# Attention A's test for values that are no numbers on ScalarE, and new orders on all engines

**Trace summary.** The page is one execution under the profiler, slowest core; times in us unless marked ns, Lnnn a source line. Parts: engine busy times, 40 slices in busy tenths (PEclk is TensorE's granted clock), DMA queues, the critical chain, the costliest instruction groups (busy, mean ns, idle before and its releaser), DMA issues. The chain is left out here.

```text
span 910.5 us, 31202 instructions
## 1 busy us (share of the span) xinstructions
PE 800.2 (88%) x11121; PEld 575.5 (63%) x11121; DVE 788.3 (87%) x2486; ACT 629.4 (69%) x1484; POOL 510.8 (56%) x922
## 2 busy tenths in 40 slices
PE   3778999998999998999999999999999998997764
PEld 1445666666666766666666766666666676665642
DVE  5667899998999989999999999999999999997642
ACT  2546777777777776777777777777778777765531
POOL 4234465665666655655666655666666665654431
PEclk9989999999999999999999999999999999998766
DMA  2000000000011110000011110000001111000000
GB/s 59 20 18 18 19 18 20 13 21 22 22 25 24 26 24 13 21 23 23 22 25 24 25 25 19 18 22 23 21 23 25 25 25 25 13 16 23 7 6 12
DMA packets 59290, 19.36 MB, mean 21 GB/s; under 512 B 40896, under 2 KB 59136, under 8 KB 59136
## 3 DMA queue, kind: packets, MB, share of 16 engines
q1 hardware_dynamic: 58560, 17.10, 8.0%
q10 hardware_dynamic: 576, 0.26, 0.1%
HBM read 5.27 MB, written 4.19 MB: 10 GB/s over the span
## 5 line engine op out<-in xcount | busy, mean ns | idle before, releaser
L445 POOL TENSOR_TENSOR f_hs<-f_h,h_inv 128x704 f32<-128x704 f32 x64 | 88.7, 1386 | 113.5 <-DVE h_inv L907 113.5
L453 POOL TENSOR_TENSOR f_hq<-f_hr,h_short 128x352 f32<-128x352 f32 x128 | 102.5, 811 | 58.3 <-DVE f_hr L745 58.2
L1079 PEld LDWEIGHTS ps_x<-wd_t,f_ht 128*128 128x128 f32 x768 | 106.5, 202 | 27.7 <-issue 12.4
L1079 PE MATMUL ps_x<-wd_t,f_ht 128*128 128x128 f32 x768 | 117.4, 292 | 4.1 <-ACT f_ht L497 4.1
L1079 PE MATMUL ps_g<-wgu_t,f_xt 128*128 128x352 f32 x256 | 102.0, 481 | 4.4 <-DVE f_g L933 2.3
L428 POOL TENSOR_TENSOR f_xs<-f_xn,x_inv 128x256 f32<-128x256 f32 x64 | 54.7, 855 | 83.5 <-DVE x_inv L891 83.5
L1079 PE MATMUL ps_u<-wgu_t,f_xt 128*128 128x352 f32 x256 | 97.6, 462 | 0.6 <-issue 0.6
L1239 PE MATMUL ps_x<-ident,f_hq 128*128 128x128 f32 x384 | 68.9, 290 | 32.6 <-POOL f_hq L453 14.3
L819 DVE TENSOR_REDUCE mx<-ps_s 128x8 f32<-128x512 f32 x128 | 82.4, 685 | 12.6 <-PE ps_s L1079 12.1
L563 ACT ACTIVATE f_hlift<-f_hs 128x704 bf16<-128x704 f32 x64 | 50.6, 791 | 54.9 <-POOL f_hs L445 54.9
L497 ACT ACTIVATE probs_t<-ps_pt 128x512 f32<-128x512 f32 x128 | 76.3, 596 | 13.4 <-PE ps_pt L1181 13.3
(11 more groups left out here) (164 smaller groups left out, 2080.3 us busy)
## 6 DMA issues: line engine op xcount, KB each, us to landing
v_win<-v_s SPq DMA_DIRECT2D x448, 16.0 KB, 1.8
x_ln<-in_L_attn_a_x_dram SPq DMA_DIRECT2D x32, 128.0 KB, 2.3
out_dram<-y_out SPq DMA_DIRECT2D x32, 128.0 KB, 2.1
v_win<-v_s SPq DMA_DIRECT2D x64, 8.0 KB, 1.8
ffn_raw<-in_L_ffn_w_down_dram SPq DMA_DIRECT2D x1, 176.0 KB, 3.1
ffn_raw<-in_L_ffn_w_gate_dram SPq DMA_DIRECT2D x2, 64.0 KB, 3.7
ffn_raw<-in_L_ffn_w_up_dram SPq DMA_DIRECT2D x2, 64.0 KB, 3.0
w_raw<-in_L_attn_a_wq_w_dram ACTq DMA_DIRECT2D x1, 64.0 KB, 2.2
```

What stands on the lines that cost most here:

```text
L445: pool.tensor_tensor(f_hs[:, c].rearrange("p (b k) -> p b k", k=FP4_BLOCK), f_h[:, c].rearrange("p i (b k) -> p (i b) k", k=FP4_BLOCK), h_ ...
L453: pool.tensor_tensor(f_hq[:, c, i, 0:FF].rearrange("p (b k) -> p b k", k=FP4_BLOCK), f_hr[:, c, i * FF:i * FF + FF].rearrange("p (b k) -> ...
L1079: return pe.matmul(out, lhsT, rhs, start=start, stop=stop, skip_group_check=True)
```

**Timings so far.**

| what | value |
|---|---|
| median of 3 runs | 917.75 us (908.64 to 919.88) |
| the profiled execution's own time | 912.28 us |
| its span | 910.5 us, mean granted TensorE clock 0.968 |
| TensorE matmuls (PE) busy | 800.2 us, 88% |
| VectorE (DVE) busy | 788.3 us, 87%, 2486 instructions |
| ScalarE (ACT) busy | 629.4 us, 69%, 1484 instructions |
| GpSimd (POOL) busy | 510.8 us, 56% |
| DVE `h_round`, 128x704, one (timeline at 455.97 us) | 0.83 us |
| ACT `f_tanh`, 128x352, mean of 128 | 459 ns |
| ACT `probs_t`, 128x512, mean of 128 | 596 ns |
| ACT plain copy, 128x256 (`o_t`, timeline at 449.68 us) | 0.38 us |
| SyncE in one turn (timeline): `place_v` issues | from 454.37 us to 465.00 us, each about 0.6 us |
| then the store, then the load of the next x | issued at 465.64 us and 466.27 us |
| DVE `a_stats` on that x, after 0.40 us of waiting for the load | starts 468.54 us |

**Reference program.**

```python
x = x + attn_a(layernorm(x))   # 16 heads of 8, window of 32 rows, q and k rms-normed
x = x + ffn(layernorm(x))      # gate/up 128->352, silu, down; inputs and weights in blocks of 16, fp4
x = x + attn_b(layernorm(x))   # one head of 128, causal
x = x + ffn(layernorm(x))      # the same weights again

# inside attn_a, the part that the change touches:
attn = softmax(where(allowed, q @ k.T * scale, -inf))
out = attn @ v
out = where(isfinite(out), out, 0)     # the test for values that are no numbers
return out.reshape(b, l, d) @ wo.T + wo_b
```

**Patch.** The first of the two instructions moves from VectorE to ScalarE and becomes `abs(0 * o_n)` in float32, whose bits, read as integers, are the mask: zero for a finite value, not zero otherwise. The second stays and reads a mask of four bytes per value. Beside this the lists of all five engines are put in a new order; no other instruction is added, dropped or resized.

```diff
-        o_bad = sb("o_bad", [P, TILES * H * HD], U8)
+        o_bad = sb("o_bad", [P, TILES * H * HD])
-        A2_STEPS = "o_rs o_n o_bad o_ok".split()
+        A2_STEPS = "o_rs o_n o_ok".split()
 ...
 # SyncE
                 if TE.on(LAG_A1): load_x(TE)
-                if T.on(LAG_A1): place_v(T)
+                if T1.on(LAG_A1): place_v(T1)
                 if T2.on(LAG_F[1]): store(T2)
 ...
 # GpSimd: x_biased from between a_rstd_nb and h_quantised(0) to ahead of h_scaled(0)
                 if T1.on(LAG_A1): a_rstd_nb(T1)
-                if T2.on(LAG_A1): x_biased(T2)
 ...
                 if T1.on(LAG_F[1]): x_quantised(T1, 1)
+                if T2.on(LAG_A1): x_biased(T2)
                 if T1.on(LAG_F[0]): h_scaled(T1, 0)
 ...
 # ScalarE
+            def o_bad_found(T):
+                T.wait(done["a2_vec"], LAG_A2, len(A2_STEPS), A2_STEPS.index("o_n") + 1)
+                act.activation(o_bad[:], o_n[:].rearrange("p a d -> p (a d)"), ACT.Abs, scale=0.0).then_inc(done["o_bad"], 1)
 ...
+                if T2.on(LAG_F[1]): x_t(T2, 1)
+                if T2.on(LAG_B): b_tv_evac(T2)
+                if T2.on(LAG_F[1]): tanh(T2, 1, 0)
+                if T2.on(LAG_A2): probs_t_evac(T2, 1, 0)
+                if T2.on(LAG_F[0]): h_lift(T2, 0)
+                if T2.on(LAG_F[1]): tanh(T2, 1, 1)
+                if T2.on(LAG_A2): probs_t_evac(T2, 1, 1)
+                if T2.on(LAG_B): b_exp(T2)
+                if T1.on(LAG_A2): q_transposed(T1)
+                if T2.on(LAG_A2): o_bad_found(T2)
+                if T1.on(LAG_A2): k_stacked(T1)
+                if T2.on(LAG_A2): o_transposed(T2)
 ...
-                if T1.on(LAG_F[1]): x_t(T1, 1)
-                if T1.on(LAG_A2): probs_t_evac(T1, 1, 0)
-                if T1.on(LAG_B): b_tv_evac(T1)
-                if T1.on(LAG_F[1]): tanh(T1, 1, 0)
-                if T1.on(LAG_F[0]): h_lift(T1, 0)
-                if T1.on(LAG_A2): probs_t_evac(T1, 1, 1)
-                if T1.on(LAG_F[1]): tanh(T1, 1, 1)
-                if T1.on(LAG_B): b_exp(T1)
-                if T.on(LAG_A2): q_transposed(T)
-                if T.on(LAG_A2): k_stacked(T)
-                if T1.on(LAG_A2): o_transposed(T1)
 ...
 # VectorE
-            def o_bad_found(T):
-                a2_step(T, "o_n")
-                dve.tensor_scalar(o_bad[:], o_n[:].rearrange("p a d -> p (a d)"), 0.0, 0.0, ALU.mult, ALU.not_equal
-                                  ).then_inc(done["a2_vec"], 1)
             def o_guarded(T):
-                a2_step(T, "o_bad")
-                dve.copy_predicated(o_n[:].rearrange("p a d -> p (a d)"), o_bad[:], zeros[:]).then_inc(done["a2_vec"], 1)
+                T.wait(done["o_bad"], LAG_A2)
+                dve.copy_predicated(o_n[:].rearrange("p a d -> p (a d)"), o_bad[:].bitcast(I32), zeros[:]).then_inc(done["a2_vec"], 1)
 ...
                 if T2.on(LAG_A2): o_normed(T2)
-                if T2.on(LAG_A2): o_bad_found(T2)
                 if T2.on(LAG_F[0]): h_round(T2, 0)
                 if T2.on(LAG_A2): o_guarded(T2)
 ...
 # VectorE: h_scales(0) and h_inverse(0) ahead of f_residual(1, 1), a_stats behind it
                 if T1.on(LAG_F[0]): h_max(T1, 0)
+                if T1.on(LAG_A1): root_b(T1, 1)
+                if T1.on(LAG_F[0]): h_scales(T1, 0)
+                if T1.on(LAG_F[0]): h_inverse(T1, 0)
+                if T1.on(LAG_A1): root_y(T1, 1)
                 if T2.on(LAG_F[1]): f_residual(T2, 1, 1)
-                if T1.on(LAG_F[0]): h_scales(T1, 0)
-                if T1.on(LAG_A1): root_b(T1, 1)
+                if T.on(LAG_A1): a_stats(T)
 ...
 # TensorE
+                if T2.on(LAG_F[1]): gate(T2, 1, 0)
+                if T2.on(LAG_F[1]): up(T2, 1, 0)
+                if T2.on(LAG_B): b_scores(T2)
+                if T2.on(LAG_F[1]): gate(T2, 1, 1)
+                if T2.on(LAG_A2): probs_transpose(T2, 1, 1)
                 if T2.on(LAG_A2): values(T2, 0, 0)
 ...
+                if T1.on(LAG_A2): scores(T1, 1, 0)
                 if T2.on(LAG_F[0]): down(T2, 0, 1)
-                if T1.on(LAG_A2): scores(T1, 1, 0)
 ...
-                if T1.on(LAG_F[1]): gate(T1, 1, 0)
-                if T1.on(LAG_F[1]): up(T1, 1, 0)
-                if T1.on(LAG_B): b_scores(T1)
-                if T1.on(LAG_A2): probs_transpose(T1, 1, 1)
-                if T1.on(LAG_F[1]): gate(T1, 1, 1)
```

More of the change, by code:

```diff
@@ L254, in build @@
             a_aggr x_biased a_ve a_rstd a_nb a_xn a_xt_ps a_xt qk_ps qk_clipped qk_sq a1_vec qk_n
-            v_ps v_evac v_placed qk_t_ps q_t k_st s_half s_ps mx mx1 mx2 s_shift p pt_ps pt pv a2_vec o_t_ps o_t a_out y1
+            v_ps v_evac v_placed qk_t_ps q_t k_st s_half s_ps mx mx1 mx2 s_shift p pt_ps pt pv o_bad a2_vec o_t_ps o_t a_out y1
             b_vec b_aggr b_ve b_rstd b_nb b_xn b_xt_ps b_xt b_tv_ps b_tv b_s_ps b_p b_pt_ps b_pt b_out y3""".split()
@@ L468, in turn @@
                 TE, T1, T2 = T.later(-1), T.later(1), T.later(2)
+                if T2.on(LAG_A1): qk_normed(T2)
                 if T1.on(LAG_A1): a_rstd_nb(T1)
-                if T2.on(LAG_A1): x_biased(T2)
-                if T1.on(LAG_A1): head_weights(T1)
-                if T2.on(LAG_A1): weights_scaled(T2)
                 if T2.on(LAG_F[0]): h_quantised(T2, 0, 0)
                 if T2.on(LAG_F[0]): h_quantised(T2, 0, 1)
-                if T2.on(LAG_A1): weights_quantised(T2)
                 if T2.on(LAG_F[1]): h_scaled(T2, 1)
-                if TE.on(LAG_A1): triangle_mask(TE)
                 if T1.on(LAG_F[0]): f_rstd_nb(T1, 0)
-                if T1.on(LAG_A1): window_masks(T1)
                 if T1.on(LAG_F[0]): x_scaled(T1, 0)
+                if T.on(LAG_A1): triangle_mask(T)
                 if T2.on(LAG_F[1]): h_quantised(T2, 1, 0)
+                if T2.on(LAG_A1): weights_scaled(T2)
+                if T1.on(LAG_A1): head_weights(T1)
                 if T1.on(LAG_F[0]): x_quantised(T1, 0)
@@ L485, in turn @@
                 if T1.on(LAG_B): b_rstd_nb(T1)
+                if T1.on(LAG_A1): window_masks(T1)
                 if T1.on(LAG_F[1]): x_scaled(T1, 1)
                 if T1.on(LAG_F[1]): x_quantised(T1, 1)
+                if T2.on(LAG_A1): x_biased(T2)
+                if T2.on(LAG_A1): weights_quantised(T2)
                 if T1.on(LAG_F[0]): h_scaled(T1, 0)
-                if T1.on(LAG_A1): qk_normed(T1)
             all_turns(pool, turn)
@@ L663, in turn @@
                 TE, T1, T2 = T.later(-1), T.later(1), T.later(2)
+                if T2.on(LAG_F[1]): x_t(T2, 1)
[5 more added lines that the diff above has]
+                if T2.on(LAG_A2): probs_t_evac(T2, 1, 1)
+                if T2.on(LAG_A1): b_weights_evac(T2)
+                if T2.on(LAG_B): b_exp(T2)
[3 more added lines that the diff above has]
+                if T2.on(LAG_A2): o_transposed(T2)
+                if T2.on(LAG_B): b_p_transposed(T2)
+                if T1.on(LAG_A1): a_normed(T1)
                 if T2.on(LAG_F[0]): h_t(T2, 0, 0)
@@ L667, in turn @@
                 if T1.on(LAG_F[0]): f_normed(T1, 0)
+                if T1.on(LAG_A1): weights_evac(T1)
                 if T2.on(LAG_A1): weights_lift(T2)
-                if T1.on(LAG_A1): weights_evac(T1)
                 if T1.on(LAG_A1): a_x_transposed(T1)
-                if T2.on(LAG_F[0]): h_t(T2, 0, 1)
+                if T2.on(LAG_A1): b_product_evac(T2)
                 if T1.on(LAG_A2): exp(T1, 0, 0)
                 if T1.on(LAG_A2): exp(T1, 0, 1)
+                if T2.on(LAG_F[0]): h_t(T2, 0, 1)
                 if T1.on(LAG_F[0]): x_lift(T1, 0)
@@ L678, in turn @@
                 if T1.on(LAG_F[0]): x_t(T1, 0)
+                if T2.on(LAG_A1): gate_up_evac(T2, 1)
                 if T2.on(LAG_F[1]): h_t(T2, 1, 0)
                 if T1.on(LAG_F[1]): f_normed(T1, 1)
-                if T2.on(LAG_A1): b_product_evac(T2)
                 if T1.on(LAG_F[0]): tanh(T1, 0, 0)
@@ L689, in turn @@
                 if T1.on(LAG_B): b_x_transposed(T1)
+                if T2.on(LAG_A1): down_evac(T2)
                 if T1.on(LAG_A2): exp(T1, 1, 1)
-                if T1.on(LAG_A1): b_weights_evac(T1)
-                if T1.on(LAG_F[1]): x_t(T1, 1)
-                if T1.on(LAG_A2): probs_t_evac(T1, 1, 0)
-                if T1.on(LAG_B): b_tv_evac(T1)
-                if T1.on(LAG_F[1]): tanh(T1, 1, 0)
-                if T1.on(LAG_F[0]): h_lift(T1, 0)
-                if T1.on(LAG_A2): probs_t_evac(T1, 1, 1)
-                if T1.on(LAG_F[1]): tanh(T1, 1, 1)
-                if T1.on(LAG_B): b_exp(T1)
-                if T.on(LAG_A2): q_transposed(T)
-                if T.on(LAG_A2): k_stacked(T)
-                if T1.on(LAG_A2): o_transposed(T1)
[L703 to L706, removed]
             all_turns(act, turn)
@@ L1003, in turn @@
                 TE, T1, T2 = T.later(-1), T.later(1), T.later(2)
[L1004 to L1010, removed]
                 if T2.on(LAG_F[1]): gate(T2, 1, 1)
                 if T2.on(LAG_A2): o_sums(T2)
```

(58 more changed lines are left out.)

**After the run.** The edit cost 0.66% of the run time.

| | kernel before | changed kernel |
|---|---|---|
| median of 22 runs each | 913.91 us (908.64 to 920.20) | 920.50 us (916.37 to 925.91) |
| ratio, 95% interval | | 1.0066 (1.0050 to 1.0082) |
| profiled execution, span | 910.5 us | 915.5 us |

Outside the interval of its measurement the changed kernel is slower, by about 6.6 us; within a bound of 2% the two are the same. The median of the kernel before over 22 runs is 913.91 us, lower than the 917.75 us of the first three.

A forecast was written before the change was run, and what follows sets the result against it. VectorE's list, 94% busy between fill and drain, was taken to pace a turn. 917.75 - 9.4 (mask) - 8.2 (load wait) + 4 (new waits) - 1.5 (h_inverse, GpSimd order) gave about 903 us, 887 to 919 in 8 of 10 cases.

The forecast's parts named there:

- I take VectorE's list as what paces a turn: Between fill and drain: VectorE, in work for 113.06 of 120 us (94%), was taken to set the turn of 25.5 us.
- The term of 9.4 us for the mask: On VectorE: moving the mask away was to save 32 x 0.293 = 9.4 us.
- ScalarE has the room for 32 more instructions: On ScalarE, 76% busy: it could take 32 instructions of about 0.4 us, the way there and back hidden behind h_round, 0.83 us.
- VectorE no longer stands before a_stats for the load: 8.2 us at most: Load of x, put ahead of sixteen transfers of the same sequence's values: VectorE's wait for it goes, saving at most 8.2 us.
- The 1 or 2 us that were put down for an earlier h_inverse: Earlier h_inverse and the GpSimd order: perhaps 1 or 2 us gained, entered in the sum as 1.5.
- The allowance of 4 us for new waits: Around the values: part of both savings comes back as waits for TensorE and ScalarE, 4 us allowed.
- The slower way that was named: ScalarE's tanh and evacuation order: waits of o_rs and guard grow 1.06 us per turn, 934 us; slower by over 2%: 0.08.

**Why the prediction was wrong.**

903 us was predicted, with a range of 887 to 919, and 920.5 us was measured, 0.66% above the kernel before (1.0050 to 1.0082) instead of 1.6% below it. The sum started from 917.75 us, the median of three runs; the median of 22 is 913.91 us, so the changed kernel's loss of 6.6 us stands against a forecast gain of about 15.

**The main cause.** The mask (the test for values that are no numbers), 0.41 us on ScalarE, was put between two steps that TensorE's scores wait for: the evacuation of q and that of k (k_st, 1.56 us). With nothing but the mask moved, and every list as before, the kernel took 923.2 us against 914.8 us, a ratio of 1.0094 (1.0066 to 1.0121); about 0.6% of it is left when its lower granted clock (0.960 against 0.965) is allowed for, an estimate from its own runs. An instruction of the same length that computes nothing of use, in the same place, with the mask left on VectorE, cost 0.70% (0.45 to 0.96%); placed instead where ScalarE waits for GpSimd, it cost nothing (0.9993, 0.9974 to 1.0012).

**The step that failed: "I take VectorE's list as what paces a turn".** Its 94% busy time was read as the bound, so that each us taken from it would count. What rules this out: moving the mask to ScalarE with all lists as before took 3.3 us of busy time off VectorE (788.3 to 785.0) and made the kernel slower, and an additional instruction on ScalarE made a turn 0.14 to 0.16 us longer with VectorE's work unchanged. A turn is a ring of handovers. At the point in question TensorE starts the scores when the last of two has come: the guard of VectorE (the copy that writes zeros where the mask is set, which TensorE's list puts ahead of the scores), and k_st of ScalarE. All times in the following are counted from o_rs, the VectorE step that opens the test. In all eight kernels the scores start 0.42 to 0.43 us behind the guard's end, or 0.14 to 0.16 us behind k_st's end, whichever is later (medians). In the kernel before, the scores started at 2.73 us and the guard was last; without any mask they started at 2.57 us and k_st was last; with the mask on ScalarE k_st was last and they started at 2.87 us. The commonest turn followed step by step: 25.40, 25.23 and 25.53 us with the lists of before, and so did the mean turn, 25.59, 25.43 and 25.73 us.

**The term of 9.4 us for the mask** was too large as well. Leaving the mask out on both engines gave 0.56% (0.27 to 0.85%), 5.1 us. One part is the reading: 0.293 us is one instruction's duration, neighbours overlap, and VectorE's busy time fell by 4.8 us in all. The other is the next handover: with the new lists, leaving the mask out brought the guard 0.33 us forward, and the scores only 0.15 us. How the missing 4.3 us divide between the two is open. Giving the mask to ScalarE ahead of k_st turned the gain into a loss.

**"ScalarE has the room for 32 more instructions".** It had the time (76% busy) but not in that place. The prediction asked whether the way over ScalarE and back would hide behind the VectorE rounding step of 0.83 us between mask and guard, and it did: VectorE waited for the mask 0.3 us in all between 110 and 830 us. It did not ask what stands behind the mask in ScalarE's own list, where every k_st moved back by 0.3 us. That TensorE waited 0.9 us in all for k_st before could have been read as "no cost"; what was wanted is the slack, and the timeline shows k_st ending 0.28 us ahead of the scores, and where k_st is last the scores start 0.15 us behind its end (2.72 to 2.87 us). That leaves 0.13 us of slack, against the 0.3 us by which the mask moved it, and the scores start 0.14 us later.

**"VectorE no longer stands before a_stats for the load: 8.2 us at most".** The wait did go, to nothing. It was worth nothing: with the new lists and the mask on VectorE the kernel has a ratio of 1.0010 (0.9981 to 1.0040), and the wait of o_rs for the values, which comes after it in the turn, grew from 7.1 to 14.3 us. VectorE only came earlier to the same appointment with TensorE. The 1 or 2 us that were put down for an earlier h_inverse (a VectorE reciprocal that GpSimd waits for) and the order on GpSimd do not show in that ratio either, though GpSimd's waits for h_inverse fell from 79.6 to 48.1 us.

**The allowance of 4 us for new waits** was far too small. Over 28 turns VectorE waited 16.3 us more for TensorE, as much as the mask (8.2 us of durations) and the load (8.2 us) had taken together.

**The slower way that was named**, o_rs and the guard each waiting longer because of ScalarE's list, had the right engine: o_rs waited 6.7 us more over 28 turns. But it looked for the delay at the guard, which came earlier than before, and it priced 1.06 us per turn, 934 us in all, where the commonest turn grew by 0.23 us (25.40 to 25.63).

**What the new lists add** is small and not resolved. In the commonest turn they cost 0.08 to 0.10 us, whichever place the mask has; in the mean turn nothing (25.58 against 25.59 us with the mask on VectorE, 25.73 twice with it on ScalarE, 25.45 against 25.43 without it); in whole runs they show as 0.1% (within its interval) with the mask on VectorE. In every kernel that has them, and in none that has not, TensorE's weight load waits 0.36 us per turn for ScalarE's exponentials ahead of the scores that were moved ahead of the down product. What this move costs was not tried alone.

**The fill** differs between the profiles by the granted clock and not by an edit that could be named: the first four turns took 99.3 us at a clock of 0.95 in the kernel before and in the changed one alike, 105.3 us at 0.85 with the mask alone moved, and 104.6 us at 0.85 with the new lists and no mask. The runs say the same: of the changed kernel's 22, the one with the highest clock (0.974) took 917.5 us and the one with the lowest (0.958) 925.5 us. The profiles of the kernel before and of the changed one have the same clock in these turns, so it does not explain their difference; why it falls oftener in some of the kernels is not shown. Of the 5.0 us between those two profiles 3.8 us lie in the last 27 turns and 1.4 us ahead of the first o_rs.

The Trainium skill, in "Perfetto Trace Analysis", section "Identifying the Most-Contended Engine", advises to take the engine of highest occupancy first; the same page's section "Optimization Strategy" says to look at that engine's gaps and at what ends them. By busy share VectorE was such an engine, at 94% between fill and drain, but the measurement decides what work taken from it is worth: 0.56% when the mask is left out, and a loss when it goes to ScalarE. The second agrees with the traces: VectorE's gaps grew where it waits for TensorE (o_rs 7.1 to 13.8 us, y_in 0.6 to 8.4 us), and one step further back stands TensorE's new wait of 0.41 us in each turn for k_st. The Trainium skill states in "Trainium Architecture — The Big Picture", section "Inside one NeuronCore", that each engine has its own instruction stream and that they run in parallel and meet only through semaphores; the two runs with the additional instruction agree, since its price (0.7% or nothing) hung on what stood behind it in its own list.

**What to carry to other kernels.**

In a software pipeline whose three main engines are all above 75% busy between fill and drain, price a moved instruction by its place: read from the timeline how long before its consumer the next results in that engine's list are ready (here 0.28 us, 0.15 of them needed for the handover, against the 0.3 us by which an instruction of 0.41 us moved k_st), and take what it relieves only up to the next handover (here 0.15 of the 0.33 us by which the guard came earlier). A wait that goes away counts only if no later wait in the same turn takes it back. To test this on the chip, add an instruction of the same length that nobody needs, once in the doubtful place and once in a gap. When such runs are compared, put the granted clock beside each time: here 0.01 less of it went with 5.4 us more in the changed kernel's runs and 6.1 us more in those with the mask alone moved.

**What was not expected of the hardware.**

The guard's predicated copy takes the same time with a mask of 32-bit values as with one of bytes: 0.439 against 0.436 us for 128x256. The mask itself takes 0.410 us on ScalarE (abs of a scaled float32 tile, 128x256) and 0.293 us on VectorE with a byte result.

Neighbouring instructions of one engine overlap in the records: the copy q_t lasts 0.38 us, but k_st starts 0.28 us behind its start, and the mask between them, 0.41 us long, moved k_st by 0.3 us. On VectorE 9.4 us of mask made 4.8 us of busy time.
